# Cross attention stage: another order of all engines' work, with each batch's norm, routing and scatter directly behind its attention

## The diff under test

The calls in the four engines' blocks are put in another order. VectorE routes batch 0 (`shift_logits`, `choose`, `place`) before it finishes batch 1, and batch 1 before the weighted sum of batch 3; the scores of batches 2 and 3 are cut into parts that lie between other work. TensorE and ScalarE take their parts in the matching order. GpSimd scatters four calls of a batch between two `deviation`s, then the rest; `scatter_one` is there already and makes one call.

```diff
--- before.py
+++ after.py
@@ -2298,13 +2298,21 @@
                 M.constants(pool, N)
                 for b in range(B):
                     M.name_tokens(pool, N, b)
+                def scatter(b, first, last):
+
+                    for n in range(first, last):
+                        M.scatter_one(pool, N, b, n)
+
                 N.deviation(pool, 0)
+                scatter(0, 0, 4)
                 N.deviation(pool, 1)
+                scatter(0, 4, 2 * TPB)
                 N.deviation(pool, 2)
-                M.scatter(pool, N, 0, 0, TPB)
+                scatter(1, 0, 2 * TPB)
+                scatter(2, 0, 4)
                 N.deviation(pool, 3)
-                for b in range(1, B):
-                    M.scatter(pool, N, b, 0, TPB)
+                scatter(2, 4, 2 * TPB)
+                scatter(3, 0, 2 * TPB)
                 M.wait_scattered(pool)
 
             @block.tensor
@@ -2349,16 +2357,16 @@
                 pe.wait_ge(wp_in, 16)
                 output_products(0)
                 projections(3)
+                router(0)
                 output_products(1)
-                router(0)
+                M.prefix(pe, 0)
                 output_products(2)
-                M.prefix(pe, 0)
                 router(1)
-                output_products(3)
                 M.prefix(pe, 1)
                 router(2)
+                output_products(3)
+                M.prefix(pe, 2)
                 router(3)
-                M.prefix(pe, 2)
                 M.prefix(pe, 3)
 
             @block.scalar
@@ -2401,24 +2409,24 @@
                 turned_out(0)
                 projections_out(3)
                 exponentials(2)
-                turned_out(1)
                 N.normalised_even(act, 0)
                 affine(0)
-                exponentials(3)
                 M.exponentials(act, 0)
+                turned_out(1)
+                M.totals(act, 0)
                 turned_out(2)
                 N.normalised_even(act, 1)
-                M.totals(act, 0)
                 affine(1)
+                M.exponentials(act, 1)
+                exponentials(3)
+                M.totals(act, 1)
+                N.normalised_even(act, 2)
+                affine(2)
+                M.exponentials(act, 2)
                 turned_out(3)
-                N.normalised_even(act, 2)
-                M.exponentials(act, 1)
-                M.totals(act, 1)
-                affine(2)
+                M.totals(act, 2)
                 N.normalised_even(act, 3)
-                M.exponentials(act, 2)
                 affine(3)
-                M.totals(act, 2)
                 M.exponentials(act, 3)
                 M.totals(act, 3)
 
@@ -2445,16 +2453,19 @@
                     ins.then_inc(chain, 1)
                     dve.wait_ge(chain, count)
 
-                def scores(s):
+                def products(s, after, upto):
 
                     dve.wait_ge(qkv_out, (s + 1) * TPB // 2)
-                    for t in range(s + 1):
+                    for t in range(after, upto):
                         p = pd[:, t % 2]
                         step(v.tensor_tensor(grouped(p), grouped(q[:, tiles(s), :]), shared(k[:, tiles(t), :]),
                                              ALU.mult))
                         v.tensor_reduce(sc[:, first[s] + t, :], p.rearrange("p t (h d) -> p (t h) d", d=HD1), AX.X,
                                         ALU.add).then_inc(score, 1)
-                    dve.wait_ge(score, first[s] + s + 1)
+
+                def below_maximum(s):
+
+                    dve.wait_ge(score, scored_by[s])
                     f = first[s]
                     top = sc[:, f, :]
                     for t in range(1, s + 1):
@@ -2503,31 +2514,41 @@
                     dve.wait_ge(added, 2 * (s + 1))
                     N.statistics(dve, s)
 
+                scored_by = (1, 3, 6, 10)
+
+                def scores(s, after=0):
+
+                    products(s, after, s + 1)
+                    below_maximum(s)
+
                 scores(0)
                 scores(1)
                 weighted(0)
-                scores(2)
+                products(2, 0, 2)
                 finish(0)
+                scores(2, 2)
+                N.normalised_odd(dve, 0)
                 weighted(1)
-                N.normalised_odd(dve, 0)
-                scores(3)
                 M.shift_logits(dve, 0)
+                products(3, 0, 1)
+                M.choose(dve, 0, N)
+                M.place(dve, 0)
                 finish(1)
                 weighted(2)
                 N.normalised_odd(dve, 1)
-                M.choose(dve, 0, N)
+                products(3, 1, 3)
+                M.shift_logits(dve, 1)
+                scores(3, 3)
                 finish(2)
-                M.place(dve, 0)
+                M.choose(dve, 1, N)
+                M.place(dve, 1)
+                N.normalised_odd(dve, 2)
                 weighted(3)
-                N.normalised_odd(dve, 2)
-                M.shift_logits(dve, 1)
-                M.choose(dve, 1, N)
-                finish(3)
-                M.place(dve, 1)
-                N.normalised_odd(dve, 3)
                 M.shift_logits(dve, 2)
                 M.choose(dve, 2, N)
                 M.place(dve, 2)
+                finish(3)
+                N.normalised_odd(dve, 3)
                 M.shift_logits(dve, 3)
                 M.choose(dve, 3, N)
                 M.place(dve, 3)
```

## The program it belongs to

```python
ln1_out = _layernorm(hidden_states, ln1_weight, ln1_bias)
qkv = jnp.einsum('sbh,oh->sbo', ln1_out, qkv_weight)
...
scores = jnp.einsum('sbhd,tbhd->bhst', q, k) * scale           # 16 heads of 8, 4 key and value heads
scores = jnp.where(causal, scores, jnp.finfo(scores.dtype).min)
probs = jax.nn.softmax(scores, axis=-1)
attn = jnp.einsum('bhst,tbhd->sbhd', probs, v).reshape(S, B, H)
hidden_after_attn = hidden_states + jnp.einsum('sbh,oh->sbo', attn, proj_weight)
ln2_out = _layernorm(hidden_after_attn, ln2_weight, ln2_bias)
x = ln2_out.reshape(-1, H)
gate = jax.nn.softmax(jnp.einsum('th,eh->te', x, router_weight), axis=-1)
top_probs, top_idx = jax.lax.top_k(gate, TOP_K)
```

## Where the time went without the edit

| | before |
|---|---|
| time, median of 3 | 2025.06 us (2024.56 to 2025.61) |
| profiled execution | 2022.25 us, span 2020.3 us |
| TensorE, VectorE, ScalarE, GpSimd busy | 78%, 67%, 57%, 30% of the span |
| mean granted clock of TensorE | 0.879 |
| VectorE's first work of the changed stage | 1702.07 us |
| first and last scatter call begin | 1768.4 and 1857.4 us |
| first work of the next stage on TensorE | 1873.19 us |
| VectorE busy in 1760 to 1780, 1780 to 1800, 1800 to 1820 | 18.62, 12.71, 15.89 of 20 us |
| granted clock of TensorE in the same | 0.50, 0.50, 0.50 |

### Profiler output for the unedited kernel

One profiled execution on the slowest core, in us unless ns is written; L12 is line 12 of the kernel. 1 busy time (PEld: TensorE's weight loads), 2 busy tenths in 40 slices (PEclk: granted clock), 3 DMA queues, 4 the chain that ended last, 5 costly groups with the idle time before them and its releaser, 6 DMA issues. The chain is left out here.

```text
span 2020.3 us, 34429 instructions
## 1 busy us (share of the span) xinstructions
PE 1584.1 (78%) x11512; PEld 919.1 (45%) x11512; DVE 1352.2 (67%) x3452; ACT 1146.2 (57%) x2997; POOL 609.2 (30%) x680
## 2 busy tenths in 40 slices
PE   7799999999993399635999999999999954440870
PEld 3477877777773299522122222222222233340770
DVE  5655556656655142177999999999999656970643
ACT  3366666666662144343488888888888844210322
POOL 2133433633624765311001000100100011066574
PEclk8799999999996699866799999999999986655895
DMA  5155444411110477333000000000000000011754
GB/s 174 34 165 169 162 149 149 142 37 37 48 30 23 141 233 237 117 111 103 18 23 22 23 22 23 22 21 23 23 22 10 2 1 7 0 43 47 221 180 138
DMA packets 89787, 159.12 MB, mean 79 GB/s; under 512 B 18404, under 2 KB 56356, under 8 KB 89484
## 3 DMA queue, kind: packets, MB, share of 16 engines
q1 hardware_dynamic: 71884, 100.17, 16.8%
q0 software_dynamic: 17728, 56.76, 8.1%
HBM read 75.21 MB, written 65.54 MB: 70 GB/s over the span
## 5 line engine op out<-in xcount | busy, mean ns | idle before, releaser
L2137 DVE TENSOR_REDUCE q_max<-s_ps 128x1 f32<-128x1024 f32 x512 | 598.0, 1218 | 13.8 <-PE s_ps L2028 6.1
L2118 ACT ACTIVATE probs<-s_ps 128x512 f32<-128x512 f32 x1024 | 535.5, 602 | 124.3 <-PE s_ps L2049 124.2
L2028 PE MATMUL s_ps<-k_stack,q_stack 64*128 64x512 bf16 x1024 | 351.4, 396 | 16.9 <-PEq L101 8.6
L2049 PE MATMUL s_ps<-q_stack,k_stack 64*128 64x512 bf16 x1024 | 319.4, 384 | 20.3 <-ACT probs L2118 15.9
L2063 PE MATMUL o_ps<-probs,v_aug 128*32 128x512 f32 x2048 | 273.6, 606 | 0.7 <-ACT probs L2118 0.7
L2049 PEld LDWEIGHTS s_ps<-q_stack,k_stack 64*128 64x128 bf16 x1024 | 78.4, 94 | 334.5 <-ACT probs L2118 282.6
L1010 POOL TENSOR_TENSOR probs<-probs,p_rsum 128x512 f32<-128x512 f32 x128 | 133.1, 1040 | 312.6 <-DVE p_rsum L987 311.8
L889 ACT ACTIVATE probs<-s_biased,s_min 128x128 f32<-128x128 f32 (+1 forms) x512 | 197.8, 391 | 39.7 <-DVE s_min L981 38.3
L1663 POOL CAST neg_max_parts<-neg_max 16x128 bf16<-16x128 f32 x32 | 9.0, 281 | 474.5 <-DVE neg_max L2145 474.5
L753 PE MATMUL score_ps<-k_pad,q_bd 128*128 128x128 f32 x1024 | 146.6, 287 | 0.0
L981 DVE CUSTOM_DVE_ANT_0 s_biased<-score_ps,nbias 128x128 f32<-128x128 f32 (+1 forms) x512 | 115.8, 281 | 42.2 <-PE score_ps L753 41.0
(11 more groups left out here) (328 smaller groups left out, 2837.4 us busy)
## 6 DMA issues: line engine op xcount, KB each, us to landing
moe_rows<-empty_rows POOLq DMA_DIRECT2D x36, 1020.0 KB, 5.3
moe0b_wblock<-in_L_ffn_blocks SPq DMA_DIRECT2D x39, 578.0 KB, 4.0
moe1b_wblock<-in_L_ffn_blocks SPq DMA_DIRECT2D x39, 256.0 KB, 3.6
v_shift<-v_tiles SPq DMA_DIRECT2D x32, 256.0 KB, 3.5
v_shift<-v_tiles SPq DMA_DIRECT2D x32, 224.0 KB, 4.1
qk_parts_dram<-qk_parts SPq DMA_DIRECT2D x16, 384.0 KB, 2.5
q_stack<-qk_parts_dram SPq DMA_DIRECT2D x192, 32.0 KB
k_stack<-qk_parts_dram SPq DMA_DIRECT2D x192, 32.0 KB
```

Source lines behind the costliest of these rows:

```text
L2028: mm = nc.tensor.matmul(s1[u % 2][:, c * CH:(c + 1) * CH], qs[head_rows(m), quad % 4, j, qt * P:(qt + 1) * P], ks[head_rows(m), quad % 4, ...
L2049: nc.tensor.matmul(bank_of("exp", 4 * k + pos)[:], ks[head_rows(m), quad % 4, j, kt * P:(kt + 1) * P], qs[head_rows(m), quad % 4, j, half ...
L2118: nc.scalar.activation(pr[:, k % 2, HEADS[pos], :], bank_of("exp", n)[:], ACT.Exp).then_inc(sm["exp"], 1)
L2137: v.tensor_reduce(mx[:, h % 4, col:col + 1], s1[u % 2][:], AX.X, ALU.max).then_inc(sm["maxed"], 1)
```

## Expected

The prediction took GpSimd's row scatter, fed by VectorE's slots, to bound the cross attention stage: batch 3's slots at 1836 plus 16 calls of 1.26 us give 1856.4 against 1858.4, saving 2 us; 2023.0 us, between 2017 and 2030.

## Measured

Run time stayed within half a per cent, down by 0.37%.

The changed kernel takes 2016.76 us (median of 6, 2015.33 to 2018.29), the kernel before 2024.46 us (median of 6): a ratio of 0.9963 with a 95% interval of 0.9953 to 0.9973, so 5.5 to 9.5 us faster. The forecast was 2023.0 us, 2 us faster.

A forecast was written before the change was run, and what follows sets the result against it.

The forecast's parts named there:

- GpSimd and VectorE set the end of the stage: End of the cross attention stage: GpSimd's row scatter, one call per 1.26 us, sets it, fed by VectorE's slots.
- The slots of batch 0 come 22 us earlier, and this is given back at the last batch: VectorE's routing: batch 0's slots ready near 1746, about 22 us earlier, but batch 3's near 1836, not 1817.
- VectorE stands about 9 us at batch 1's logits, 12 us at the end and 8 us in smaller waits: VectorE from 1702.07 to batch 3's slots: it stands some 29 us in place of 10.
- The forecast's own end of the stage: GpSimd's end after the change: batch 3's slots at 1836 plus 16 calls of 1.26 us, given as 1856.4.
- The danger that the forecast named: Two logit waits, serial through TensorE and ScalarE, each grow 3 to 4 us, ending near 2030 us; slower had 0.20.
- The stage before ends at 1858.4 us: GpSimd's scatter end in the kernel before, read from one trace and compared with 1856.4 after the change.
- The 2 us forecast: Stage end at GpSimd: 2 us saved of a possible 5, where GpSimd alone would end the stage.

## Looking back

### Why the prediction was too small, and where the time went

**The cause of the 7 us.** The stage now ends earlier because GpSimd can start its last 48 calls earlier, by more than it then loses. All times here count from VectorE's first work in the stage. In the kernel before, those calls run without a break and waited for two things that came within 0.4 us of each other: the slots of batch 1 (the row numbers that its calls write to), at 95.0 us in one trace and 97.5 us in a second, and GpSimd's root for the norm of batch 3, which stood ahead of them in its list. These rows are from the first trace, of VectorE and GpSimd:

```profile
1786.60 0.22 DVE L1259 TENSOR_REDUCE moe_sm<-moe_ex 128x8 f32<-128x64 f32 x1 [5.61 <-ACT moe_ex L1253]
...
1797.05 0.17 DVE L1343 CAST moe_slot<-moe_place 128x16 uint32<-128x16 f32 x1
```

```profile
1795.71 1.67 POOL L160 TENSOR_TENSOR n1d_rstd<-n1d_ve,neghalf 128x8 f32<-128x8 f32 x1 [6.23 <-DVE n1d_ve L155]
```

The change moves both. The root for batch 3 stands later, between calls of batch 2, and the slots of batch 1 are written after 86.6 us in both traces of the changed kernel:

```profile
1787.63 0.17 DVE L1343 CAST moe_slot<-moe_place 128x16 uint32<-128x16 f32 x1
```

```profile
1814.20 1.67 POOL L160 TENSOR_TENSOR n1d_rstd<-n1d_ve,neghalf 128x8 f32<-128x8 f32 x1
```

The slots are earlier by VectorE's list. The weighted sum of batch 3 (11.4 us), the finishing of batch 3 (3.6 us) and half the norm of batch 2 (1.1 us) stood ahead of them and now stand behind them. Ahead of the slots, VectorE's waits grew from 6.3 to 14.2 us: 5.61 us for ScalarE's exponentials are gone, and 9.04 and 2.47 us for logits and 2.25 us for a projection are new. From batch 1's slots to the begin of the last scatter call it took 60.4 us in both traces of before. It is 64.5 us now, mostly because GpSimd has the root between the calls and waits 0.48 and 1.90 us for slots; the last of these waits is for batch 3's slots, at 131.4 us, which with 19.7 us of calls set the end at 151.1 us. So 8.4 less 4.2 is 4.2 us against the first trace, and 10.9 less 4.2 is 6.7 us against the second. The two timed comparisons gave ratios of 0.9963 and 0.9967, that is 7.5 and 6.7 us. In the two pairs of traces the changed kernel also reached the stage 1.0 and 1.3 us earlier, though nothing ahead of it was changed. Further traces of either order range from 1701.1 to 1702.5 us there, so whether any of this lasts is not shown.

**"GpSimd and VectorE set the end of the stage": right.** With GpSimd's list alone put back, and all else changed, the stage took 173.3 us in place of 151.1, since batch 0's calls then stood behind the root for batch 2 and the other 48 behind the root for batch 3, and each root waits for a late sum of VectorE. With 4.1 us of VectorE's work moved into its longest wait, in a trace that also had a stretch of full clock there, batch 3's slots and the end of the stage came 7.2 us earlier together.

**"The slots of batch 0 come 22 us earlier, and this is given back at the last batch": right as far as tested.** They came 22.5 us earlier, each trace counted from its own start. With GpSimd's first calls held back until 1751 us the time stayed at 2016.96 us and the stage at 151.1 us, so those 5 us buy nothing; the other 17 us were not tested by themselves. In the changed kernel as it is, GpSimd stands idle for 11.3 and 5.6 us later on, until batch 1's slots are there.

**"VectorE stands about 9 us at batch 1's logits, 12 us at the end and 8 us in smaller waits": right in kind, too large in sum. This is the first step that failed, by its size.** The waits were 9.04 us, 10.9 us at the end (3.03 for the root, 7.56 for the logits, 0.32 for the exponentials) and 6.5 us in the smaller ones. In sum that is 26.4 us in place of 29, so batch 3's slots came 131.4 us behind the stage's first work and not 134: a term 2.5 us too large. Of the smaller waits the one for batch 2's counts was 1.03 us, against 2.30 us in the kernel before: TensorE had full clock in the projection just ahead of the counts (1.16 us, against 2.08 us at the lower clock). In a trace of the changed order without that stretch the wait was 2.30 us again, so about half of the 2.5 us is the clock's. The forecast's own end of the stage, 1836 plus 16 calls of 1.26 us, is 1856.2 and not 1856.4 us, which changes nothing. The danger that the forecast named, that each of the two waits for logits grows by 3 to 4 us, did not come: they were 9.04 and 7.56 us in both traces.

**"The stage before ends at 1858.4 us": this is the second step that failed, as large as the first.** The forecast took one trace as the kernel's usual course. Its execution, at 2022.25 us, was near the fast end of what this kernel gives (47 timed ones of before lay between 2021.56 and 2026.64 us, two of them below 2022.25). TensorE was at full clock then, in the stretch where batch 0's logits came: its 16 matmuls took 1.95 us. In a second trace of the same kernel they took 3.59 us at the lower clock. VectorE, which had not waited in the first, stood 2.54 us for them, and the stage took 157.8 us in place of 155.3. With two calls of VectorE exchanged so that 3.6 us of other work covers this wait, the kernel before took 155.3 us for the stage although the clock was low, and 2020.89 us in place of 2023.85 (ratio 0.9988, 0.9979 to 0.9997). The changed order had this wait at the lower clock in both of its traces, so its own stage was the same twice. This is the second mis-sized term, 2.5 us. The 2 us forecast and the two terms make 7 us. That most executions of the kernel before pay these 2.5 us is inferred from the 0.6 to 4.2 us that the exchange saved; only two of them were traced.

The Trainium skill's page "TensorE: Matmul & The Clock Gate", Part 1 ("The HAM clock gate"), says that the array is throttled by default, that activity releases it, and that the point at which this happens differs from run to run. The traces agree: one program, two executions, a granted clock of 0.77 and 0.59 from 1720 to 1740 us. By that sentence the forecast should have asked whether a full-clock stretch between two lower ones comes again.

**What did not gain.** The later stages took 162.9 and 162.6 us before and 162.7 and 162.4 us after, though TensorE was silent some 20 us less ahead of them (37.4 us against 57.9 us). How early GpSimd makes its very first call did not gain either, as far as 5 us show it.

### What to carry to other kernels

When engines run fixed lists, read for each batch when its hand-over comes and how much serial work is behind it; here 5 us of an earlier first hand-over paid nothing, and the one in the middle, which starts the last run of calls, paid. An earlier hand-over also needs the receiving engine's list changed: with GpSimd's old list the same slots ended the stage 22 us later. Before a gain of a few us is summed from one trace, compare that trace's own time with the timed ones, and look for a stretch of full clock on a latency chain that may not come again. A wait that depends on the clock can be covered by work that is ready without it: exchanging two calls saved 3 us here (0.6 to 4.2).

### What the runs showed of the hardware

- TensorE's clock was granted differently in executions of one program at the same place, in short stretches (granted clock 0.77 and 0.59 in the same 20 us): batch 0's logits took 1.95 us in one and 3.59 us in the other. With the turnings ahead of them, at 0.60 and 1.06 us, they were ready 3.4 us later behind the stage's first work, and 2.5 us of it became a wait of VectorE.
- Indirect DMA calls on GpSimd begin every 1.26 us back to back, a few of them up to 2.1 us apart; the last 48 before average 1.27 us. In the profile 0.96 us of it is busy and 0.30 us "issue", and a call lands 2.3 us after its issue (median). The Trainium skill's page "DMA: Bandwidth & Descriptors", section "Anatomy of one DMA — SWDGE (gpsimd) path", puts about 2.0 us of fixed time on one DMA, most of it the confirmed landing. The 2.3 us agree with that; but for calls on end it is the 1.26 us that count.
